# The channel maximum of two prunings: ScalarE Sign passes with accumulation, or VectorE maxima over half images

**Profile.** The page is one execution under the profiler, slowest core; times in us unless marked ns, Lnnn a source line. Parts: engine busy times, 40 slices in busy tenths (PEclk is TensorE's granted clock), DMA queues, the critical chain, the costliest instruction groups (busy, mean ns, idle before and its releaser), DMA issues.

```text
span 140.6 us, 2495 instructions
## 1 busy us (share of the span) xinstructions
PE 114.0 (81%) x832; PEld 77.3 (55%) x832; DVE 88.3 (63%) x293; ACT 65.4 (46%) x157; POOL 59.7 (42%) x128
## 2 busy tenths in 40 slices
PE   0677769868997999999996868799999996699900
PEld 0465434534553556665664856687777755467600
DVE  3888792322957365371636636546656966999990
ACT  5002221728586669595775616222224983443210
POOL 3564821800083388683989689830010021400000
PEclk9999999999999999999999999869999999999996
DMA  4993597995999699920000000000000000000646
GB/s 97 354 397 154 140 257 194 222 215 193 205 220 312 215 221 217 215 66 5 2 0 0 5 0 0 0 0 0 0 5 2 0 0 0 0 5 0 254 168 252
DMA packets 7357, 16.13 MB, mean 115 GB/s; under 512 B 944, under 2 KB 944, under 8 KB 7344
## 3 DMA queue, kind: packets, MB, share of 16 engines
q1 hardware_dynamic: 6192, 13.20, 35.8%
q10 hardware_dynamic: 1152, 2.77, 5.4%
HBM read 10.84 MB, written 5.13 MB: 114 GB/s over the span
## 4 chain that ended last, share of the span: by engine, by line
PE 41%; DVE 17%; issue 13%; POOL 10%; DMA 10%; ACT 5%; POOLq 1%; DVEq 1%; SPq 1%; ACTq 0%
PE bank L848 11%; PE bank L862 6%; DMA shared<-scratch 5%; PE bank L989 5%; DVE part L703 4%; PE bank L963 3%; DMA scratch<-X 3%; PE bank L972 3%; PE bank L886 2%; ACT hid L1108 2%; PE bank L817 2%; PE bank L966 2%; DMA fst<-first_in 2%; DVE T L620 2%; PE bank L794 2%
## 5 line engine op out<-in xcount | busy, mean ns | idle before, releaser
L848 PE MATMUL bank<-shared,dw_stack 96*32 96x288 f32 x384 | 26.6, 409 | 2.2 <-DMA shared<-scratch 2.2
L848 PEld LDWEIGHTS bank<-shared,dw_stack 96*32 96x32 f32 x384 | 10.8, 109 | 12.3 <-DMA shared<-scratch 3.1
L1108 ACT ACTIVATE hid<-bank,bn_bias,bn_inv 128x288 f32<-128x288 f32 x16 | 8.6, 587 | 15.3 <-PE bank L862 15.3
L794 PE MATMUL bank<-X,fst 128*128 128x192 f32 (+4 forms) x56 | 15.0, 359 | 0.0
L1084 ACT ACTIVATE X<-bank,x_bias 128x288 f32<-128x288 f32 x16 | 7.3, 500 | 14.2 <-DVE x_bias L430 12.3
L817 PE MATMUL bank<-X,l_b 128*128 128x288 f32 x32 | 10.2, 433 | 2.0 <-ACT X L1084 1.3
L862 PE MATMUL bank<-hid,pw_b 128*128 128x288 f32 x32 | 9.9, 430 | 2.1 <-DVE pw_b L531 1.7
L1096 ACT ACTIVATE hid<-bank,bn_bias,s 128x288 f32<-128x288 f32 x16 | 8.6, 577 | 5.1 <-PE bank L848 5.1
L794 PEld LDWEIGHTS bank<-X,fst 128*128 128x128 f32 x56 | 10.2, 220 | 0.5
L886 PE MATMUL bank<-y_t 128*128 128x128 f32 x72 | 10.1, 286 | 0.4 <-ACT y_t L1120 0.4
L1267 POOL TENSOR_SCALAR Y<-X_means,x_r,x_nmr 128x576 f32<-128x576 f32 x8 | 10.0, 1249 | 0.8
(11 more groups left out here) (188 smaller groups left out, 250.7 us busy)
## 6 DMA issues: line engine op xcount, KB each, us to landing
shared<-scratch SPq DMA_DIRECT2D x24, 312.0 KB, 6.5
scratch<-X ACTq DMA_DIRECT2D x8, 338.0 KB, 4.1
X<-x_in SPq DMA_DIRECT2D x8, 288.0 KB, 4.9
out<-X_means SPq DMA_DIRECT2D x8, 288.0 KB, 2.6
lat<-late_in SPq DMA_DIRECT2D x1, 480.0 KB, 6.6
fst<-first_in SPq DMA_DIRECT2D x1, 256.0 KB, 2.9
vec<-vectors_in SPq DMA_DIRECT2D x1, 55.0 KB, 1.8
```

Of the source, the lines that this page charges most:

```text
L794: nc.tensor.matmul(bank[:, 0:cols], ident, X[:, 0, 0:cols], start=True, stop=True)
L848: ins = nc.tensor.matmul(ps_conv[h][g * CG:(g + 1) * CG, 0:HALF], dw_stack[:, g * KS + kw, :], window[:, h * HR:(h + 1) * HR, kw:kw + W], ...
L1108: nc.scalar.activation(half(hid2[:, b % 2, :], h), ps_turn[h][:, 0:HALF], ACT.Relu, bias=bn_bias[:, 1:2], scale=bn_inv[:, 1:2]).then_inc(h ...
```

**Starting point.**

| | before |
|---|---|
| time, median of 3 runs | 141.78 us (141.74 to 142.53) |
| the profiled execution: its own time | 142.4 us |
| the profiled execution: its span | 140.6 us |
| TensorE busy | 114.0 us (81%) |
| VectorE busy | 88.3 us (63%) |
| ScalarE busy | 65.4 us (46%) |
| GpSimd busy | 59.7 us (42%) |
| chain that ended last, by engine | PE 41%, DVE 17%, issue 13%, POOL 10%, DMA 10%, ACT 5% |

**Reference program.**

```
def _prune(x, thresh):
    amax = jnp.max(jnp.abs(x), axis=(2, 3), keepdims=True)
    return jnp.where(amax < thresh, jnp.zeros_like(x), x)

h = depthwise3x3(x, dw_w) + dw_b
h = _prune(relu(_bn(h, bn1...)), 4.0)
h = conv1x1(h, pw_w) + pw_b
h = _prune(relu(_bn(h, bn2...)), 0.001)

x = x + routed_1x1(_gn(x))
x = x + second_block(_gn(x))            # the block above
x = x + rotated_whitening(_gn(x))       # 128x128 covariance over all 8 images, 10 Newton steps
x = x + coordinate_attention(_gn(x))
```

**Patch.** Both Sign passes and their sums (`above1`, `above2`) go. VectorE takes the maximum of each half of `hid` and `hid2` with a `tensor_reduce` as soon as that half has been evicted, and one `scalar_tensor_tensor` makes the mask from the two maxima and the threshold, which is now stored with a positive sign. The semaphores `above1_ready` and `above2_ready` go too (that part of the diff is left out).

```diff
--- before.py
+++ after.py
@@ -184,12 +184,12 @@
         x1_r = sb("x1_r", [128, B])
         s1 = sb("s1", [128, B])
         hid = sb("hid", [128, 2, N])
-        junk = sb("junk", [128, N])
-        above1 = sb("above1", [128, B])
+        junk = sb("junk", [128, 1])
+        max1 = sb("max1", [128, B, 2])
         mask1 = sb("mask1", [128, B])
         pw_b = sb("pw_b", [128, 2, 128])
         hid2 = sb("hid2", [128, 2, N])
-        above2 = sb("above2", [128, B])
+        max2 = sb("max2", [128, B, 2])
         mask2 = sb("mask2", [128, B])
         X2_means = sb("X2_means", [128, B, WITH_MEANS])
         X2 = X2_means[:, :, 0:N]
...
@@ -520,21 +520,31 @@
             l0_weights(4)
             x1_squares(3)
 
+            def maxima(peak, source, ready, b):
+                for h in range(2):
+                    dve.wait_ge(ready, 2 * b + h + 1)
+                    n = step(nc.vector.tensor_reduce(peak[:, b, h:h + 1], half(source[:, b % 2, :], h), AX_X, ALU.max))
+                return n
+
             def pw_weights(b):
 
-                dve.wait_ge(above1_ready, b + 1)
+                n = maxima(max1, hid, hid_ready, b)
                 if b == 0:
                     dve.wait_ge(late_loaded, 16)
+                    dve.wait_ge(thresh_set, 1)
                 if b >= 2:
                     dve.wait_ge(pw_done, 2 * b - 2)
-                after(step(nc.vector.tensor_scalar(mask1[:, b:b + 1], above1[:, b:b + 1], -N + 0.5, None, ALU.is_gt)))
+                after(n)
+                after(step(nc.vector.scalar_tensor_tensor(mask1[:, b:b + 1], max1[:, b, 0:1], max1[:, b, 1:2],
+                                                          thresh[:, 0:1], ALU.max, ALU.is_ge)))
                 nc.vector.tensor_scalar(pw_b[:, b % 2, :], pw_t, mask1[:, b:b + 1], None,
                                         ALU.mult).then_inc(pw_b_ready, 1)
 
             def second(b):
 
-                dve.wait_ge(above2_ready, b + 1)
-                after(step(nc.vector.tensor_scalar(mask2[:, b:b + 1], above2[:, b:b + 1], -N + 0.5, None, ALU.is_gt)))
+                after(maxima(max2, hid2, hid2_ready, b))
+                after(step(nc.vector.scalar_tensor_tensor(mask2[:, b:b + 1], max2[:, b, 0:1], max2[:, b, 1:2],
+                                                          thresh[:, 1:2], ALU.max, ALU.is_ge)))
                 nc.vector.scalar_tensor_tensor(rows(X2[:, b, :]), rows(hid2[:, b % 2, :]), mask2[:, b:b + 1], inner(b),
                                                ALU.mult, ALU.add, accum_out=x2_sums[:, b, 0:1]).then_inc(x2_ready, 1)
                 dve.wait_ge(x2_ready, b + 1)
...
@@ -1095,9 +1105,6 @@
                     act.wait_ge(conv_done, 2 * b + h + 1)
                     nc.scalar.activation(half(hid[:, b % 2, :], h), ps_conv[h][:, 0:HALF], ACT.Relu,
                                          bias=bn_bias[:, 0:1], scale=s1[:, b:b + 1]).then_inc(hid_ready, 1)
-                act.wait_ge(hid_ready, 2 * b + 2)
-                nc.scalar.activation(junk[:, :], hid[:, b % 2, :], ACT.Sign, bias=thresh[:, 0:1],
-                                     accum_out=above1[:, b:b + 1]).then_inc(above1_ready, 1)
 
             def second(b):
 
...
@@ -1107,9 +1114,6 @@
                     act.wait_ge(pw_done, 2 * b + h + 1)
                     nc.scalar.activation(half(hid2[:, b % 2, :], h), ps_turn[h][:, 0:HALF], ACT.Relu,
                                          bias=bn_bias[:, 1:2], scale=bn_inv[:, 1:2]).then_inc(hid2_ready, 1)
-                act.wait_ge(hid2_ready, 2 * b + 2)
-                nc.scalar.activation(junk[:, :], hid2[:, b % 2, :], ACT.Sign, bias=thresh[:, 1:2],
-                                     accum_out=above2[:, b:b + 1]).then_inc(above2_ready, 1)
 
             def turned_pixels(b):
                 for c, tiles in enumerate(tiles_of(b)):
...
@@ -1208,8 +1212,8 @@
             def after(n):
                 pool.wait_ge(pool_step, n)
 
-            nc.gpsimd.memset(thresh[:, 0:1], -DW_THRESH)
-            nc.gpsimd.memset(thresh[:, 1:2], -PW_THRESH).then_inc(thresh_set, 1)
+            nc.gpsimd.memset(thresh[:, 0:1], DW_THRESH)
+            nc.gpsimd.memset(thresh[:, 1:2], PW_THRESH).then_inc(thresh_set, 1)
 
 
             nc.gpsimd.memset(X1[:, :, 0:PH:PH - 1, :], 0.0).then_inc(pads_set, 1)
```

More of the change, by code:

```diff
@@ L281, in blocks_kernel @@
         conv_done, hid_ready = sem("conv_done"), sem("hid_ready")
-        above1_ready, pw_b_ready, pw_done = sem("above1_ready"), sem("pw_b_ready"), sem("pw_done")
-        hid2_ready, above2_ready, x2_ready, x2_sums_ready = (
-            sem("hid2_ready"), sem("above2_ready"), sem("x2_ready"), sem("x2_sums_ready"))
+        pw_b_ready, pw_done = sem("pw_b_ready"), sem("pw_done")
+        hid2_ready, x2_ready, x2_sums_ready = (
+            sem("hid2_ready"), sem("x2_ready"), sem("x2_sums_ready"))
         x2_stat_done, x2_nm_ready, x2_ve_ready, x2_r_ready, y_ready = (
```

**After the run.** Run time went up by 4.3%.

| | before | changed |
|---|---|---|
| time, median | 142.16 us (4 runs) | 148.63 us (147.34 to 151.54, 4 runs) |
| ratio | | 1.0433, 95% interval 1.0368 to 1.0498 |
| second measurement: time, median | 142.84 us (13 runs) | 148.82 us (2 runs), ratio 1.0466 (1.0313 to 1.0619) |
| profiled execution of the second measurement | | 148.91 us, span 146.8 us |
| TensorE / VectorE / ScalarE busy | 114.0 / 88.3 / 65.4 us | 119.6 / 103.2 / 53.2 us |

Some executions run a few per cent longer than others of the same kernel; medians are over all runs, ratios leave these out. The kernel is some 6 us slower: outside the range and beyond "within 1%".

A forecast was written before the change was run, and what follows sets the result against it. TensorE was taken as nearly always busy from 36 to 78 us, so only its waits count: -1.04 + 0.9 + 0.3 + 0.3 = about +0.5 us, giving 142.2 us, range 140.9 to 143.6.

The forecast's parts named there:

- within 1%: Whole kernel: time changes by no more than 1% either way; chance 0.72.
- A pair of maxima costs about 0.75 us: VectorE: two half-image maxima, about 0.4 us each, estimated from a whole-image reduction of 743 ns.
- The second pruning comes 0.5 us earlier on every image: Behind the second eviction: a 0.4 us maximum replaces a Sign of 0.8 to 0.9, gaining 0.5 us.
- The loop up to pw_b grows by 0.25 to 0.3 us: From one pointwise matmul to the next pw_b: gains 0.5, loses 0.75, net +0.25 to +0.3 us.
- Between the waits at 51.77 and 76.29 us TensorE's own work hides it: Pointwise matmuls between those times: TensorE has work of its own, so the loop's delay adds nothing.
- Where TensorE already waits, at images 3 and 7, it costs 0.3 each: At 51.77 and 76.29 us, where TensorE waits 0.31 and 1.40 us for pw_b: +0.3 us each.
- The pw_b of the last images is delayed by the maxima alone: Late pw_b on VectorE: the summed delay counted 0.75 us of maxima against 0.5 gained, with no GpSimd term.
- The way to slower: pw_b late for every image, VectorE stretched beside GpSimd: seven times 0.3 plus 0.9, 144.3 us; slower by over 1%, 0.16.
- At image 1 TensorE waits 0.8 to 0.9 us, and the 1.04 us wait for ScalarE vanishes: First block: second pointwise matmul starts 0.8 to 0.9 us later; the 1.04 us eviction wait at 43.37 can vanish.
- An earlier last pruning brings nothing, as GpSimd's chain sets the end: Behind the last image: a chain over GpSimd sets the end, so an earlier last pruning gains nothing.

The follow-up runs named there:

- second measurement: The changed kernel run once more without any edit, for a profile with a full granted clock; 148.82 us, median of 2, ratio 1.0466.
- all the variants: The changed kernel with only one pruning moved, with squares later, folds later, or both later; 142.99 to 147.65 us.
- both edits: The whole change, with VectorE's squares of X2(b) behind pw_weights(b+1) and GpSimd's folds behind its last image; 145.68 us, ratio 1.0284.

**Why the prediction was wrong.**

The forecast was 142.2 us, within 1% of before; measured were 148.6 us (ratio 1.0433). **The main cause is the first pruning.** Its two maxima and the mask stand on VectorE directly in front of the pointwise weights pw_b, which TensorE waits for, whereas the Sign pass had run on ScalarE meanwhile. With only this pruning moved, the stretch from image 0's pointwise matmul to image 7's grew by 3.85 us; with only the second moved it changed by -0.05 us and the time by a ratio of 1.0052 (0.9977 to 1.0127); with both it grew by 4.87 us. The turn from a pointwise matmul to the next pw_b was 5.11 us in the steady part before, 6.10 with only the first pruning moved and 5.15 with only the second.

Point by point:

- *A pair of maxima costs about 0.75 us.* Nearly right: 0.80 us in the timeline, 442 ns each.
- *The second pruning comes 0.5 us earlier on every image.* **Wrong, and the step that failed first.** It comes 0.03 us earlier (3.01 against 3.04 us from pointwise matmul to masked image). The forecast let the maximum of the first half run while ScalarE evicted the second. But VectorE works in order, and the variances of the image before (`x2_variances`, three 128x1 operations) stand ahead of it. They wait for a matmul that TensorE issues behind the pointwise one: VectorE sat idle for 1.45 us and was done with the variances at 70.78 (70.63 + 0.15), when ScalarE had evicted both halves (by 70.71). Both maxima, 0.80 us, and a 0.22 us mask stood where the Sign's wait had been.
- *The loop up to pw_b grows by 0.25 to 0.3 us.* **Wrong in size:** it grew by 1.02 us, from 5.11 to 6.13: nothing gained, and 1.05 lost between the masked image and pw_b. The maxima are 0.80 of that; the new mask (0.22 for 0.14 us), the gap ahead of it and the squares (1.18 for 1.09 us) are the rest.
- *Between the waits at 51.77 and 76.29 us TensorE's own work hides it.* **Wrong as a consequence.** TensorE needs 6.1 to 6.2 us an image; 5.11 plus a pw_b of 0.29 left 0.7 us of slack, 6.13 plus 0.29 leaves none, and the interval became 6.46 us. The slack was never worked out: a delay of 0.3 would have fitted in it, one of 1.0 did not. The intervals ending at images 4, 5 and 6 grew by 0.37, 0.24 and 1.53 us, where the forecast had nothing.
- *Where TensorE already waits, at images 3 and 7, it costs 0.3 each.* Too small: these intervals grew by 1.24 and 0.91 us. About 0.6 of the 1.24 is contention: the mask of image 2 took 0.83 us instead of 0.22 beside a GpSimd fold of 0.79.
- *The pw_b of the last images is delayed by the maxima alone.* A term was missing. The pw_b of image 6 came when GpSimd began a fold of 1.40 us and took 1.44 us instead of 0.29, that of image 7 took 0.82 beside a fold of 0.79 (0.93 in the kernel before). With GpSimd's folds moved behind its last image the last four intervals were equal (6.47 to 6.48 us) and the stretch 1.66 us shorter.
- *The way to slower: pw_b late for every image, 0.3 us each, and VectorE's passes stretched beside GpSimd's, 144.3 us.* This is what happened: TensorE waited for pw_b at six of seven images. It was priced too low, as it took the same 0.3. Its sum is also off: seven times 0.3 and 0.9 on the 141.8 us of before give 144.8, and 143.7 if the 1.04 us vanish.
- *At image 1 TensorE waits 0.8 to 0.9 us, and the 1.04 us wait for ScalarE vanishes.* Right in kind, a little off in size: 1.06 us there, and 0.26 left of the 1.04. The two intervals changed by +1.21 and -0.63 us, net +0.58 where the forecast had -0.14.
- *An earlier last pruning brings nothing, as GpSimd's chain sets the end.* Right as far as seen: VectorE's last masked image comes no earlier, and from image 7's pointwise matmul to the first Newton matmul it is 12.3 us before and after.

That in this stretch the order of VectorE's work counts, and not its amount, is shown by moving work alone: with the squares of each image behind pw_b and GpSimd's folds behind its last image, the whole change takes 45.23 us for the stretch, 0.5 above before, although VectorE is busy 101.9 us against 88.3.

What stays open: 4.9 of some 6 us are accounted for. In the profiles the changed kernel began the stretch 2.3 us later and its Newton steps were 1.0 us shorter than before. The second goes with a spell of low clock in the profile of before (0.74 of full on average from 88 to 93 us, against 1.00 in the changed kernel's). The first comes in part from slow matmuls in the first 25 us; but the other profile of the changed kernel, without them, also began it 1.1 us later, after longer waits for a DMA, and so did all the variants, 0.7 to 1.4 us later. There is one profile of before, and whether the change has a part in this is not shown. The kernel with both edits is back in the stretch but not in the whole time (ratio 1.0284, 1.0177 to 1.0391): in its profile 1.3 us lie ahead of the stretch and 1.1 us between it and the Newton steps, and that the change has no part in the former is not shown either.

On the contention, the Trainium skill (SBUF — State Buffer, section "Who interferes with whom") states that a VectorE instruction with two SBUF inputs contends with a GpSimd one that reads SBUF, that `tensor_scalar` can as well in its two-port modes, that `tensor_reduce` on this chip never does, and that the loser waits for the whole instruction. The traces agree: in the changed kernel all 32 maxima took 435 to 448 ns, many of them beside GpSimd's passes, while the new mask, which has two inputs, took 0.22 us or, beside a fold, 0.83, and pw_b 0.29 us or up to 1.44. With the squares of each image moved behind pw_b they took up to 0.89 and 1.52 us. The old one-input mask took 143 to 154 ns in all 16 cases of the kernel before.

**What to carry to other kernels.**

When work moves from a side engine to the engine on the loop, price the whole turn of the loop, in program order, and set it beside the pace of the engine that limits: a slack of 0.7 us swallows 0.3 and not 1.0. A pass that could start early does so only if nothing ahead of it in its engine's order waits for something later; look at what the engine last waited for, not only at when the data is there. A shift in time also changes which of GpSimd's instructions one of VectorE's runs beside. And a stretch of the kernel that is back to its old length is no proof for the whole time: compare both.

**What the runs showed of the hardware.**

Which GpSimd instruction VectorE's ran beside decided its duration. In the changed kernel, in the timeline of all engines:

```profile
74.89 1.40 POOL L1285 TENSOR_TENSOR fold<-fold 128x576 f32<-128x576 f32 x1
74.92 1.44 DVE L540 TENSOR_SCALAR pw_b<-lat,mask 128x128 f32<-128x128 f32 x1
```

VectorE's row begins 0.03 us behind GpSimd's and ends 0.07 us behind it. In the kernel with the squares behind pw_b even the 128x1 mask, which reads two maxima, took 0.87 us beside a fold of 0.80. There VectorE's row begins first (70.05 against 70.11) and still ends with the fold (70.92 and 70.91), so the starts in the rows do not tell which of the two will be held up.

The matmuls of the first 25 us, which no edit touches, ran at two speeds in different executions. The same matmul pair in the kernel before:

```profile
10.18 0.75 PE L817 MATMUL bank<-X,l_b 128*128 128x288 f32 x2
```

and in the second profile of the changed kernel:

```profile
10.49 1.31 PE L827 MATMUL bank<-X,l_b 128*128 128x288 f32 x2
```

though the granted clock is listed as full (1.00) in both; in the latter this lasted until 24 us, and the stretch began 2.3 us later. Not all of that is due to it: the first profile of the changed kernel had the fast pairs there and began the stretch 1.1 us later than before. Other executions had the slow pairs for shorter. A second kind of spell is seen in the granted clock itself, below full for several microseconds: from about 31 to 44 us in the first profile of the changed kernel (0.50, the lower of its two levels, from 33 to 37 us; TensorE had been busy for 2.4 us of the 3 before), and at the start of the Newton steps in that of before (0.74 on average from 88 to 93 us; TensorE had been busy for 8.0 us of the 10 before). A comparison of two profiles should therefore be made stage by stage, and a whole-time difference of 1 to 2 us not be read from one pair.
